# The first batch's normalisation beside the last four image tiles, and inverse roots of the last two batches on VectorE

### Which function is being tuned?

```python
h = _L0_tok_ref(x, ...)                                   # image: 16 x 3136 rows
h = jnp.concatenate([h, _L0_txt_ref(x_txt, ...)], axis=1) # text: 77 rows more, 6 layers
h = h + _L0_attn_ref(_layernorm(h, axis=-1), ...)
h = h + _L0_ffn_ref(_layernorm(h, axis=-1), ...)

def rmsnorm(x, g):
    n = jnp.linalg.norm(x, axis=-1, keepdims=True)
    return x / jnp.maximum(n, 1e-12) * g * x.shape[-1] ** 0.5
# _L0_attn_ref
xn = rmsnorm(x, g_pre)
q, k, v = jnp.split(xn @ w_qkv, 3, axis=-1)
q = jax.nn.softmax(q, axis=-2) * SCALE
k = jax.nn.softmax(k, axis=-1)            # over all rows of the batch
out = rmsnorm(out @ w_out + b_out, g_out)
# _L0_ffn_ref
probs = jax.nn.softmax(x @ gate_w + gate_b, axis=-1)
idx = jnp.argmax(probs, axis=-1)
pos = (jnp.cumsum(one_hot, axis=0) * one_hot).sum(-1).astype(jnp.int32) - 1
buf = jnp.zeros((E, C, D)).at[idx, pos_safe].set(x, mode='drop')
hmid = jax.nn.relu(jnp.einsum('ecd,edf->ecf', buf, w1) + b1[:, None, :])
ybuf = jnp.einsum('ecf,efd->ecd', hmid, w2) + b2[:, None, :]
```

### What was edited?

The last four image tiles are now those of batches 12 to 15 instead of 0 to 3, so that batch 0 is complete after 108 tiles; its text rows (and those of batches 1 to 7) are stored by themselves. X of batch 0 is loaded in the first of the four tiles, and its sum, centring, square (ScalarE), inverse root, XN and FX are made in the second to fourth. So that these buffers have memory of their own then, others (HE, WE, R, XE among them) take the place over the first stage's buffers. For the last rr2 and the last two rr3, VectorE makes the root by shifts and three Newton steps (`inverse_root`) in place of GpSimd's power. In the last batch ScalarE squares 18 of the 27 row groups of the second norm and VectorE the other 9. In the third stage the first four tile numbers are read and their experts' weights loaded ahead of the wait for the scatters.

```diff
-            return (n, l) if n < NB else (4 + 2 * l + n - NB, GROUPS - 1)
+            if l == LAYERS:
+                return NB - 4 + n, GROUPS - 1
+            return (n, l) if n < NB else (2 * l + n - NB, GROUPS - 1)
...
+        MOST_ACT = 18
+        def is_last(b):
+            return isinstance(b, int) and b >= NB
...
@@ sync @@
+            sp.wait_ge(z["ln_out"], LN_LAST - 1)
+            store_text(0)
+            for n in range(4):
+                i = LAYERS * PER_LAYER + n
+                b, g = tile_place(LAYERS, n)
+                if n == 0:
+                    for par in range(2):
+                        sp.wait_ge(stored[par], 16 * (LAYERS * PER_LAYER // 2) + 16)
+                    sp.wait_ge(z["h_text"], 16)
+                    load_x(0, 0)
+                if n < 2:
+                    sp.wait_ge(z["prod_done"], NCH * i + NCH)
+                    load_tile(n % 2, *tile_place(LAYERS, n + 2))
+                store_tile(i, n % 2, b, g)
+            load_x(1, 1)
+            sp.wait_ge(z["ln_out"], LN_LAST + 1)
+            store_text(1)
...
+            firsts = [tile_number(q) for q in range(4)]
+            for q in range(4):
+                load_experts(firsts[q], q)
             for par in range(2):
                 sp.wait_ge(scat[par], 16 * CH * (NB // 2) + 16)
             for q in range(4):
-                load_r(q, q)
+                load_rows(firsts[q], q)
...
@@ scalar @@
+            def square_x(b):
+                act.wait_ge(z["f_xc"], b + 2)
+                fn(SQ[:, :, :], XC[:, :, :], ACT.Square).then_inc(z["f_sq"], 1)
...
                 if n == 1:
                     square_ln(2 * K + 1, GB, NB)
+                if n == 2:
+                    square_x(-1)
                 add_bias(i)
...
                     if post1 and g == 6:
                         act.wait_ge(z["p_ms"], b)
-                        square_h2(1 - par, 0, 7)
+                        square_h2(1 - par, 0, 7 if b < NB else MOST_ACT)
...
@@ gpsimd @@
-                if post1:
+                if post1 and not is_last(b):
                     pool.wait_ge(z["p_ss"], b)
                     gp.tensor_tensor(rr2[:, :], vv2[:, :], halfneg[0:CP, 0:CH], ALU.pow).then_inc(z["p_pow"], 1)
...
-                if post1:
+                if post1 and not is_last(b + 1):
                     pool.wait_ge(z["p_v3"], b)
                     gp.tensor_tensor(rr3[:, :], vv3[:, :], halfneg[0:CP, 0:CH], ALU.pow).then_inc(z["p_pw3"], 1)
...
@@ vector @@
+            cp0 = Chain(dve, z["fd"], 0)
             for n in range(4):
                 i, par, rounds = LAYERS * PER_LAYER + n, n % 2, LAYERS * 9 + n // 2 + 1
                 products(i, par, rounds, 0, 2)
...
                 if n == 1:
                     ln_variance(2 * K + 1, GB, NB)
+                    sum_x(cp0, -1, 1, -1)
                 if n == 2:
                     dve.wait_ge(z["ffw"], FFW * LAYERS)
                     ln_scale(2 * K + 1, 0, GB, NB)
                     add_bias2(K, 1)
+                    centre_x(-1, 1)
+                if n == 3:
+                    root_x(cp0, -1, 1, False)
+                    scale_x(-1, 1)
+                    factor_x(cp0, -1, 1)
             add_ffn(K, 1)
...
+            def inverse_root(o, v):
+                n = nt[:, 0:CH]
+                tail.after(ve.tensor_scalar(o.bitcast(I32), v.bitcast(I32), 1, None, ALU.logical_shift_right))
+                tail.after(ve.tensor_scalar(o.bitcast(I32), o.bitcast(I32), -1.0, MAGIC, ALU.mult, ALU.add))
+                for _ in range(3):
+                    tail.after(ve.tensor_tensor(n, o, o, ALU.mult))
+                    tail.after(ve.scalar_tensor_tensor(n, n, -0.5, v, op0=ALU.mult, op1=ALU.mult))
+                    tail.after(ve.scalar_tensor_tensor(o, n, 1.5, o, op0=ALU.add, op1=ALU.mult))
...
+                        if is_last(b):
+                            rest = SQ3[:, MOST_ACT:CH, :]
+                            shape = [CP, CH - MOST_ACT, C]
+                            tail.after(ve.tensor_tensor(rest, row1[:, MOST_ACT:CH, 0:C],
+                                                        bc(ms[:, MOST_ACT:CH].unsqueeze(2), shape), ALU.add))
+                            tail.after(ve.tensor_tensor(rest, rest, rest, ALU.mult))
+                            tail.after(ve.reduce_sum(vv3[:, MOST_ACT:CH], rest, AX))
```

More of the change, by code:

```diff
@@ L199, in early_fusion @@
         ctx = outer
[L202 to L205, removed]
         XR = [sb(f"XR{i}", [CP, CH, C]) for i in range(2)]
@@ L211, in early_fusion @@
         QT = [sb(f"QT{i}", [P, N]) for i in range(2)]
+        HE = [sb(f"HE{i}", [P, 2, 2, PAIR]) for i in range(2)]
+        WE = [sb(f"WE{i}", [P, WPK]) for i in range(4)]
+        R = [sb(f"R{i}", [SP_, 4, RW]) for i in range(4)]
+        XE = [sb(f"XE{i}", [P, PAIR]) for i in range(2)]
+        X = [sb(f"X{i}", [CP, CH, C]) for i in range(2)]
+        XC = sb("XC", [CP, CH, C])
+        SQ = sb("SQ", [CP, CH, C])
+        XN = sb("XN", [CP, 2 * NP, C])
         FS = [sb(f"FS{i}", [CP, CH]) for i in range(2)]
@@ L249, in early_fusion @@
         SLOT = [sb(f"SLOT{i}", [CP, CH], I32) for i in range(2)]
-        R = [sb(f"R{i}", [SP_, 4, RW]) for i in range(4)]
         RX = [sb(f"RX{i}", [SP_, 4, C]) for i in range(2)]
-        XE = [sb(f"XE{i}", [P, PAIR]) for i in range(2)]
-        HE = [sb(f"HE{i}", [P, 2, 2, PAIR]) for i in range(2)]
         YE, GE_, FM, CE, EQ = (QT[0][0:SP_, n * 4 * C:(n + 1) * 4 * C].rearrange("p (j c) -> p j c", c=C)
@@ L261, in early_fusion @@
         IDX = [sb(f"IDX{i}", [SP_, 4], I32) for i in range(4)]
-        WE = [sb(f"WE{i}", [P, WPK]) for i in range(4)]
         YTS = sb("YTS", [P, PAIR])
@@ L282, in early_fusion @@
             p_lg p_d p_ex p_rt p_tri p_slot p_es p_t2 p1 p2 o_st s_sc0 s_sc1 crd
-            e_in0 e_in1 e_in2 e_in3 e_x e_xt e_xc e_h e_hm e_ym e_yc e_yb e_y e_o ed wpk u_count u_mm ud u_out u_st e_s0 e_s1 e_s2 e_s3""".split()
+            e_in0 e_in1 e_in2 e_in3 e_x e_xt e_xc e_h e_hm e_ym e_yc e_yb e_y e_o ed tl wpk u_count u_mm ud u_out u_st e_s0 e_s1 e_s2 e_s3""".split()
         z = {n: sem(n) for n in names}
@@ L330, in early_fusion @@
         FFW = 144
+        LN_LAST = 4 * LAYERS
         def held_over(t, final=False):
@@ L483, in _ @@
                     store_tile(i, n % 2, b, g)
[L484 to L496, removed]
             def load_x(b, par):
@@ L500, in load_x, with store_text @@
                              h_f[bass.ds(b * (N * C), N * C)].rearrange("(p f) -> p f", p=CP)).then_inc(x_in[par], 16)
+            def store_text(g):
+                sp.dma_start(h_d.rearrange("(b n) c -> n b c", b=NB)[IMG:N, GB * g:GB * g + GB, :],
+                             XNt[:, GB * g:GB * g + GB, :]).then_inc(z["h_text"], 16)
+            sp.wait_ge(z["ln_out"], LN_LAST - 1)
[15 more added lines that the diff above has]
+            store_text(1)
             def store_h(b, par):
@@ L505, in store_h @@
                              ROW[par][:, :, 0:C]).then_inc(z["o_st"], 16)
-            load_x(0, 0)
-            load_x(1, 1)
+            for par in range(2):
+                sp.wait_ge(stored[par], 16 * (56 + 1))
+            sp.wait_ge(z["h_text"], 32)
             sp.wait_ge(z["f_xr"], 1)
@@ L521, in _, with tile_number, load_experts, load_rows @@
                 store_h(b, b % 2)
[L524 to L529, removed]
+            def tile_number(i):
+                return sp.value_load(used_d[bass.ds(i, 1), 0:1], min_val=0, max_val=E * TILES_E - 1)
+            def load_experts(tile, q):
+                sp.dma_start(WE[q][:, :], experts_d[tile // TILES_E]).then_inc(e_in[q], 16)
+            def load_rows(tile, q):
                 sp.dma_start(R[q][:, :, :].rearrange("p j c -> p (j c)"),
@@ L532, in load_r @@
                              ).then_inc(e_in[q], 16)
-                sp.dma_start(WE[q][:, :], experts_d[e]).then_inc(e_in[q], 16)
+            def load_r(i, q):
+                tile = tile_number(i)
+                sp.wait_ge(z["e_o"], i - 3)
+                load_rows(tile, q)
+                load_experts(tile, q)
             sp.wait_ge(z["wpk"], 80)
@@ L1100, in square_h2 @@
                     last = fn(SQ3[:, j, :], ROW[par][:, j, 0:C], ACT.Square, bias=ms[:, j:j + 1], accum_out=vv3[:, j:j + 1])
-                if j1 == CH:
+                if j1 in (CH, MOST_ACT):
                     last.then_inc(z["p_v2s"], 1)
@@ L1133, in batch @@
                         copy_q(bq, pq, gq)
-                    if post2 and g == 0:
+                    if post2 and g == 0 and b <= NB:
                         square_h2(par, 13, 20)
-                    if pre and g == 1:
-                        act.wait_ge(z["f_xc"], b + 2)
-                        fn(SQ[:, :, :], XC[:, :, :], ACT.Square).then_inc(z["f_sq"], 1)
+                    if pre and g == 1 and b >= 0:
+                        square_x(b)
                     if post2 and g == 3:
@@ L1166, in batch @@
```

(90 more changed lines are left out.)

### What did one profiled run look like?

How to read it: one execution, slowest core, us unless ns; L and a number is a source line. 1 busy time by engine, 2 the same in 40 slices (tenths; PEclk the granted TensorE clock), 3 DMA queues, 4 the chain that set the end, 5 groups by cost and what they waited for, 6 DMA issues and landing times.

```text
span 2839.5 us, 53958 instructions
## 1 busy us (share of the span) xinstructions
PE 2283.3 (80%) x18477; PEld 1619.5 (57%) x18477; DVE 1997.0 (70%) x4497; ACT 1601.8 (56%) x4030; POOL 1260.9 (44%) x1143
## 2 busy tenths in 40 slices
PE   4999999999999999499888888888870466666673
PEld 3776766777777776377666666766660233333331
DVE  4677777767777776478888888888852366666664
ACT  2555555555555555166667666676651465566653
POOL 1001110001100110002777777777778577777777
PEclk9999999999999999598888887888775687888877
DMA  3322323223232232001211121111111233332221
GB/s 89 100 81 81 89 82 93 82 81 90 84 92 81 81 89 75 30 13 36 55 39 41 39 51 38 32 33 42 29 17 18 59 92 84 85 86 73 62 62 29
DMA packets 211237, 178.31 MB, mean 63 GB/s; under 512 B 104151, under 2 KB 189382, under 8 KB 211031
## 3 DMA queue, kind: packets, MB, share of 16 engines
q1 hardware_dynamic: 176151, 158.92, 20.4%
q0 software_dynamic: 34880, 16.62, 3.1%
HBM read 114.99 MB, written 73.50 MB: 66 GB/s over the span
## 4 chain that ended last, share of the span: by engine, by line
PE 39%; issue 22%; POOL 21%; DVE 9%; DMA 5%; ACT 3%; POOLq 1%; SPq 0%; DVEq 0%; ACTq 0%
PE PS L563 34%; POOL slots_scratch L1244 16%; POOL out L1274 4%; DMA out<-OE,IDX 4%; PE PS L633 2%; ACT S L982 1%; PE PS L612 1%; POOL rr L1258 1%; DVE QT L1764 1%; DVE QT L1761 1%; DVE QT L1763 1%; DVE OE L1765 1%; PE PS L617 1%; DVE QT L1754 1%; DVE QT L1758 1%
## 5 line engine op out<-in xcount | busy, mean ns | idle before, releaser
L1244 POOL DMA_INDIRECT slots_scratch<-ROW,SLOT x432 | 536.1, 1241 | 129.6 <-issue 129.6
L1274 POOL DMA_INDIRECT out<-OE,IDX x436 | 457.9, 1050 | 151.7 <-issue 117.4
L1334 DVE SCALAR_TENSOR_TENSOR TS<-S,PA 128x448 f32<-128x448 f32 x448 | 269.1, 621 | 126.8 <-ACT S L982 126.5
L982 ACT ACTIVATE S<-PS,b2c 128x448 f32<-128x448 f32 (+1 forms) x560 | 316.5, 628 | 66.3 <-PE PS L563 64.6
L563 PE MATMUL PS<-WQ,XNT 64*119 64x128 f32 x2592 | 297.4, 336 | 19.4
L982 ACT ACTIVATE RX<-R 126x64 f32<-126x64 f32 x436 | 156.3, 429 | 265.1 <-DMA WE<-experts_scratch 265.1
L1231 POOL COPY XB<-XNt 77x128 f32<-77x128 f32 x96 | 50.1, 522 | 575.7 <-PE PS L563 481.5
L563 PEld LDWEIGHTS PS<-WQ,XNT 64*119 64x119 f32 x2592 | 220.5, 214 | 106.6 <-PE PS L563 70.5
L563 PE MATMUL PS<-H,w2c 64*128 64x224 f32 x2240 | 279.5, 376 | 0.0
L1218 POOL TENSOR_TENSOR strs<-st,halfneg 77x8 f32<-77x8 f32 (+1 forms) x25 | 42.1, 1685 | 453.0 <-DVE st L1307 453.0
L563 PE MATMUL PS<-TS,w3c 128*64 128x224 f32 x2240 | 231.4, 353 | 0.0
(11 more groups left out here) (236 smaller groups left out, 5164.7 us busy)
## 6 DMA issues: line engine op xcount, KB each, us to landing
PA<-in_x_pad SPq DMA_DIRECT2D x224, 145.0 KB, 2.9
PB<-in_x_pad SPq DMA_DIRECT2D x224, 116.0 KB, 2.8
WE<-experts_scratch SPq DMA_DIRECT2D x109, 193.5 KB
slots_scratch<-zeros SPq DMA_DIRECT2D x96, 178.5 KB, 2.8
R<-slots_scratch SPq DMA_DIRECT2D x109, 133.9 KB
X<-h_scratch SPq DMA_DIRECT2D x16, 803.2 KB
out<-ROW SPq DMA_DIRECT2D x16, 803.2 KB
h_scratch<-OT SPq DMA_DIRECT2D x112, 112.0 KB, 1.9
```

The costliest lines, as they stand in the source:

```text
L982: return nc.scalar.activation(o, i, f, **kw)
L1244: gp.indirect_dma_start(out=slots_d[:, :], out_offset=bass.IndirectOffsetOnAxis(ap=SLOT[par][:, j:j + 1], axis=0), in_=ROW[par][:, j, :], ...
L1274: gp.indirect_dma_start(out=out_rows, out_offset=bass.IndirectOffsetOnAxis(ap=IDX[q][:, k4:k4 + 1], axis=0), in_=OE[q][:, k4, :], in_offse ...
L1334: ve.scalar_tensor_tensor(TS[0:m, c, :].rearrange("p (r w) -> p r w", w=HW), S[0:m, c, :].rearrange("p (r w) -> p r w", w=HW), 1.0, views( ...
```

### How fast was the old version?

| | before |
|---|---|
| median of 3 runs | 2845.67 us (2843.72 to 2846.6) |
| profiled execution, its time | 2841.59 us |
| its span | 2839.5 us |
| PE busy | 2283.3 us (80%) |
| DVE busy | 1997.0 us (70%) |
| ACT busy | 1601.8 us (56%) |
| POOL busy | 1260.9 us (44%) |
| L1244 POOL indirect DMA to slots_scratch, 432 | 536.1 us, mean 1241 ns |
| L1252 POOL power rr2, 16 | 74.7 us, mean 4670 ns |

### What was predicted before the run?

Two stretches with TensorE idle were taken to lie whole on the path, with GpSimd's scatters limiting the tail. Passage 14, powers 14 and earlier fetches 2 sum to 30 us, from 2845.67 to 2815.5 us, range 2806 to 2825.

### What happened to the run time?

The kernel now needs 0.81% less time.

The changed kernel takes 2821.64 us (median of 4 runs, 2819.72 to 2824.29), the kernel before 2844.69 us (4 runs): a ratio of 0.9919, 95% interval 0.9902 to 0.9936, or 23 us less. The profiled execution spans 2817.9 us against 2839.5.

What follows compares the result with a forecast made beforehand.

Steps and rivals of the forecast that it cites:

- the passage from the image tiles to the batches: Between image tiles and batches: TensorE idles 22.73 us before XN's transposes; at most 22.4 us go, some 14 us left.
- the tail of the second stage: GpSimd's unbroken scatters until 2224.05 and ScalarE's start at 2229.92: 14 us from powers plus 2 us from earlier fetches.
- three powers of 4.7 us: In GpSimd's scatter stream: three powers, 4.7 us each, are taken out, so 14 us go.
- weights loaded early: After the last scatter: expert weights and tile numbers fetched earlier let ScalarE start about 2 us sooner.
- GpSimd's stream was the limit: Tail: the last batch's slots already come about 7 us before GpSimd needs them, so GpSimd stays the limit.
- the price of X's load beside the tiles: Last four image tiles: the third tile's PA and PB loads queue behind X, an estimated 3.5 us given back.
- X's normalisation off the path: Before TensorE's first transposes of XN: with XN made earlier they need only the setup, at most 22.4 us saved.
- square of XC ahead of the MT copy: Third of the last four tiles: XC (1.96) and ScalarE's square (1.64) put MT about 4 us later.
- root and XN ahead of the feed-forward's add: Last four tiles, VectorE: root and XN, some 8 us, overrun its wait for the feed-forward by about 1.
- strongest way to a slower kernel: X load and square stall four tiles beyond 22 us saved, scatters stretch by the powers' cost: about 2853; slower 0.02.

### Why was the prediction right, and which term of it was mis-sized?

The forecast was 30 us less, 2815.5 us with a range of 2806 to 2825; measured were 2821.64 and 23 us less. It had two stretches, the passage from the image tiles to the batches and the tail of the second stage, and the second of them held.

**The main cause of the gain is the tail.** GpSimd issues the scatters of the last batches without a break, and the expert stage waits for the last. The forecast took three powers of 4.7 us out of that stream, 14 us, and 2 us for weights loaded early. With batch 0's normalisation put back behind the tiles and only this part of the change kept, the kernel took 2831.53 us, 15 to 16 less than before; the trace of the changed kernel has 14.0 us less from the first transposes of XN up to the last scatter and 2.1 less from there to the first expert rows (that step took 6.95 and 7.04 us in the two kernels that load the weights late, and 4.65 to 4.85 in the six that load them early). VectorE's Newton steps took 2.4 to 2.5 us each, and the last batch's slots came at 2148.9, 19 us before GpSimd could use them (27 scatters at 1.39 us end at 2205.3), where before they had 7. So GpSimd's stream was the limit, as forecast. That the 14.0 us equal the forecast so closely is in part luck: the last 81 scatters with the three powers took 131.8 us and without them 116.6, 15.2 less or 5.1 us for each power, and 1.2 us were lost in the second stage ahead of them, which nothing here explains.

**The step that failed is the price of X's load beside the tiles.** The forecast put 3.5 us on PA and PB of the third of the last four tiles being queued behind X, without a row for it; it was 11.8. An estimate from the kernel before would have come out higher: at the 169 to 180 GB/s at which X moved there with nothing beside it, its bytes alone take 4.6 to 4.9 us. This is how the passage comes out, by delays of the changed kernel against the one before, counted from VectorE's OT copy of the 108th tile in both:

| | forecast | measured |
|---|---|---|
| X's normalisation off the path | 22.4 | 22.4 |
| PA and PB behind X | 3.5 | 11.8 (the third tile's mix, 1140.0 against 1128.2) |
| square of XC ahead of the MT copy | 4 | 4.1 (MT at 1146.2, 15.9 late) |
| root and XN ahead of the feed-forward's add | 1 | 1.2 (add at 1159.1, 17.1 late; VectorE overran by 1.0 of it) |
| left | 14 | 5.3 |

The times of the kernel before in the table have 0.5 us added, by which its OT copy came sooner. With batch 0's normalisation beside the tiles, but all of GpSimd's powers kept and the experts' weights loaded late, the kernel took 2840.59 us, 5.8 less than before.

The 11.8 us have two parts. One is the wait: 9.06 us until PB landed. The other is what TensorE does behind it: this is the changed kernel in stretches around the wait (TensorE's busy time with its matmuls is the second figure; the last three columns are granted clock, DMA share, GB/s):

```profile
1112.00:1118.00 6.00, 6.00 (x60) 4.16 (x56) 3.90 (x9) 2.90 (x6) 0.00 (x0) 1.00 0.30 71
1118.00:1128.00 10.00, 1.53 (x13) 0.94 (x12) 3.09 (x6) 2.49 (x5) 0.00 (x0) 0.79 0.83 166
1128.00:1135.00 7.00, 6.41 (x40) 4.16 (x40) 1.33 (x3) 0.96 (x2) 0.40 (x1) 0.57 0.08 28
1135.00:1142.00 7.00, 7.00 (x67) 4.72 (x64) 6.45 (x11) 3.72 (x7) 1.23 (x1) 1.00 0.07 19
```

Two microseconds within the wait, in the same columns:

```profile
1125.00:1127.00 2.00, 0.00 (x0) 0.00 (x0) 0.00 (x0) 0.00 (x0) 0.00 (x0) 0.50 0.68 142
```

The clock fell from 1.00 (2.4 GHz) to 0.50 (1.2 GHz) during the wait, and the convolution that followed took 2.51 us for the 12 matmuls that took 1.36 us at the second tile. 11.8 - 9.06 leaves 2.7 us for that. The Trainium skill, "TensorE: Matmul & The Clock Gate", section "HAM oscillation — how this bites in real kernels", tells of waits for a DMA that leave the next work at the lower clock. This trace agrees, with 0.50 granted behind the 9.06 us.

Why X cost more than its bytes is shown too. With X's load moved behind the third tile's loads, and nothing else, the third tile's wait vanished and the kernel took 2815.8 us. With X left in front but issued as 112 partitions and 7 instead of 119, the wait was 3.97 us and the kernel took 2814.3. A load of X alone keeps the 16 DMA engines 0.46 and 0.45 busy, near 7/16 = 0.44. The reading that fits is that X's 803 KB lie on 7 engines, an estimated 115 KB on each, and that every PA and PB transfer, spread over all, has parts that wait on those 7. No trace here tells the engines apart, and while X and the tile's loads were in flight together the share was 0.89 to 1.07, so this much is argued; that the order and the split each shorten the wait is measured. The Trainium skill, "DMA: Bandwidth & Descriptors", section "Why a DMA increments its semaphore by 16 and not by 1", says that a DMA uses the largest number of engines up to 16 that divides the slowest dimension, if larger than 1, of both its source and its destination. By that it would be 7 for 119 partitions and 16 for 112. The share of 0.45 and the wait that fell with the split agree with it.

**The other two terms held, but are not separate.** They are ScalarE's square of XC ahead of the third tile's MT copy (4 us forecast, 4.1 measured) and VectorE's root and XN ahead of the feed-forward's add (1 and 1.2). With the square moved from the third tile to the fourth, TensorE's 3.68 us wait for MT was gone and the kernel took 2823.5 us, no less than with it: VectorE then waited 3.75 us for the square, and the root and XN ended as late as before. Adding the two terms was right only in the order that the change has.

**What the forecast had as its strongest way to a slower kernel** (tiles stalled by more than the 22 us saved, and scatters stretched) did not come. The stalls added up to 17.1 of the 22.4 us, so its first half was nearer than its small chance implied; the scatters' mean was 1237 ns against 1241.

### What carries over to other kernels?

A load moved into a busy stage is priced by what it makes the next loads of that stage wait, so look up how many DMA engines it keeps busy when it runs alone, and issue it behind the loads that TensorE needs next. A stall of the engine that sets the pace costs its length, and it can cost more at the lower clock: behind the waits of 9.06 and 3.97 us TensorE's next 12 matmuls took 2.51 and 1.81 us, behind those of 1.69 and 1.00 us they took 1.36, as without a wait. Work taken out of a stream that runs without a gap to the end of a stage shows in the stage's end, as long as the stream's input stays ahead of it; its price is what the stream shortens by (5.1 us for each power here), not the busy time of the operation (4.7).

### What did the runs show that was not expected?

X's load of 803 KB at 119 partitions ran at 169 to 180 GB/s with the DMA engines 0.45 busy; split in 112 and 7 partitions, X and the tile's loads together moved 212 to 247 GB/s instead of 145 to 197.

The second stage's length moved by some microseconds with the moment at which TensorE's clock came back in the first batches. Two stretches of 10 us of the kernel that has batch 0's normalisation beside the tiles and nothing else of the change, and the same two, counted from the first transposes of XN, of the changed kernel:

```profile
1238.92:1248.92 10.00, 9.15 (x46) 6.87 (x44) 7.69 (x11) 3.27 (x7) 0.00 (x0) 0.50 0.00 0
1248.92:1258.92 10.00, 9.81 (x54) 8.52 (x54) 7.33 (x20) 4.52 (x7) 0.00 (x0) 0.50 0.00 0
```
```profile
1239.16:1249.16 10.00, 9.45 (x47) 7.36 (x49) 7.00 (x10) 3.60 (x8) 0.00 (x0) 0.50 0.00 0
1249.16:1259.16 10.00, 9.62 (x96) 8.18 (x93) 8.58 (x21) 6.72 (x15) 0.00 (x0) 0.95 0.01 2
```

In the second stretch the first kernel stays at 0.50 and shows 54 matmuls, and the changed one is at 0.95 and shows 96; the first power of the second stage came 103.1 us after the first transposes in the one and 98.1 us in the other. The kernel with the square moved showed the same late return (102.9 us). At the last scatter less was left of it: from the first transposes the first kernel took 1052.9 us to get there, 3.9 more than the kernel before, and the one with the square moved 1037.4, 2.4 more than the changed one. The kernels before and after this change both had the early return (98.1 us), so their difference doesn't rest on it. Why the clock comes back at different moments stays open. The kernel with X behind the tile's loads took 1035.0 us for this stretch and the one that also has X in two transfers 1040.3, enough to hide what the split may have brought there.
